# A depthwise convolution on TensorE: one wait per PSUM bank, turns written out, and three tap tables in place of two

### What is the reference?

```python
weight = codebook[_IDX] * _SIGNS            # 128 channels x 7 x 7
out = lax.conv_general_dilated(x, weight, window_strides=(1, 1), padding=((3, 3), (3, 3)),
                               feature_group_count=128) + bias[None, :, None, None]

x = x + _L0_conv_ref(_ln_c(x), ...)
t = _to_tokens(x)
t = t + _L0_ffn_ref(_ln_t(t), ...)          # 8 experts, 2 per token
x = _from_tokens(t, x)
x = x + conv(_ln_c(x), codebook, bias)      # the change is here
t = _to_tokens(x)
t = t + _L1_ffn_ref(_ln_t(t), ...)          # 8 experts, 2 per token, with a capacity
```

### What does the change do?

There is a third tap table. It lies where the buffers `y_in8` of the tail of the stage before lay, and GpSimd clears it once these are read; the clearing of `quad_all`, which lies there too, moves behind the last emptying. Group g uses table g modulo 3. TensorE's four turns are written out, and from the second turn on bank n waits for the emptying of bank n of the turn before. The third table's arrivals are counted on the semaphore `tapw_in` behind earlier counts, and two chains of VectorE's are likewise counted on semaphores that others have used. VectorE's loop over the turns stays.

```diff
@@ -156,6 +156,8 @@
 NCG = C // CG
 EDGE = KER // 2
 EDGES_IN, DOWN_IN = 32 * PAIRS, 16
+TOEPS = 3
+TOEP_SEMS = (("toep_in0", 0), ("toep_in1", 0), ("tapw_in", 16 * KER * KER))
 WEIGHT_PARTS = {4: range(0, 3), 6: range(3, 10), 7: range(10, 16)}
 DX = 2 * IMG - 1
 
@@ -283,6 +285,9 @@
         xn = arena.take(2, P, NBLK // 2)
         arena.at = phase
         toep = [arena.take(CG, 12, IMG) for _ in range(2)]
+        behind = arena.at
+        toep.append(arena.take(CG, 12, IMG))
+        arena.at = behind
         y_in8 = [arena.take(KB, 2, P) for _ in range(2)]
         assert arena.at <= front_end
 
@@ -470,12 +475,12 @@
 
             def load_toep(g):
 
-                if g >= 2:
-                    sp.wait_ge(sem("conv_done"), CG // 4 * (g - 1))
+                if g >= TOEPS:
+                    sp.wait_ge(sem("conv_done"), CG // 4 * (g - TOEPS + 1))
                 for y in range(4):
                     src = taps[:, CG * g:CG * g + CG].rearrange("i c a x -> i c (a x)")
-                    sp.dma_start(toep[g % 2][IMG * y:IMG * y + IMG, :, y + 1:y + 1 + KER].rearrange("p c a x -> p c (a x)"), src
-                                 ).then_inc(sem(f"toep_in{g % 2}"), 16)
+                    sp.dma_start(toep[g % TOEPS][IMG * y:IMG * y + IMG, :, y + 1:y + 1 + KER].rearrange("p c a x -> p c (a x)"), src
+                                 ).then_inc(sem(TOEP_SEMS[g % TOEPS][0]), 16)
 
             sp.wait_ge(sem("z_ready"), 8 * (PAIRS - 1))
             sp.wait_ge(sem("g2_ready"), 8 * PAIRS)
@@ -520,10 +525,10 @@
                     sp.wait_ge(sem("x2_ready"), CHUNKS + n - 1)
                 load_results(y_in8, f"y_in{n % 2}", CHUNKS // 2 + n, n % 2)
             sp.wait_ge(sem("taps_out"), 16 * IMG)
-            for g in range(2):
+            for g in range(TOEPS):
                 sp.wait_ge(sem("toep_zero"), g + 2)
                 load_toep(g)
-            for g in range(2, NCG):
+            for g in range(TOEPS, NCG):
                 load_toep(g)
 
 
@@ -685,6 +690,8 @@
             g.affine_select(out=next_less, in_=next_less, compare_op=ALU.not_equal, fill=1.0, base=P - 1,
                             pattern=[[-1, P]], channel_multiplier=1).then_inc(sem("hot_const"), 1)
             pool.wait_ge(sem("x2_ready"), CHUNKS + TAIL)
+            g.memset(toep[2].rearrange("p a b c -> p (a b c)"), 0.0).then_inc(sem("toep_zero"), 1)
+            pool.wait_ge(sem("x3_ready"), C // 4)
             g.memset(quad_all, 0.0).then_inc(sem("hot_const"), 1)
             pool.wait_ge(sem("hot_const"), 3)
 
@@ -972,16 +979,17 @@
 
             def channels(turn):
                 for n in range(8):
-                    s, cc = (n // 2) % 2, 4 * (n % 2)
+                    g, cc = 4 * turn + n // 2, 4 * (n % 2)
+                    s = g % TOEPS
                     if n % 2 == 0:
-                        pe.wait_ge(sem(f"toep_in{s}"), 64 * (2 * turn + n // 4 + 1))
-                    if not isinstance(turn, int):
-
-                        pe.wait_ge(sem("x3_ready"), 8 * turn)
+                        name, base = TOEP_SEMS[s]
+                        pe.wait_ge(sem(name), base + 64 * (g // TOEPS + 1))
+                    if turn:
+                        pe.wait_ge(sem("x3_ready"), 8 * (turn - 1) + n + 1)
                     for c in range(4):
                         chan = 32 * turn + 4 * n + c
                         dst = banks[n][:, P * c:P * c + P]
-                        src = xn[:, :, bass.ds(chan, 1), :].rearrange("p h c k -> p h (c k)")
+                        src = xn[:, :, chan:chan + 1, :].rearrange("p h c k -> p h (c k)")
                         w = toep[s].rearrange("p c a x -> p c (a x)")[:, cc + c]
                         t.matmul(dst, w[:, P:2 * P], src, start=True, stop=True)
                         dk = dst.rearrange("p (h b k) -> p h b k", h=2, k=KB)
@@ -993,7 +1001,8 @@
                                      skip_group_check=True)
                     m.then_inc(sem("conv_done"), 1)
 
-            repeat(pe, 0, NCG // 4, channels)
+            for turn in range(NCG // 4):
+                channels(turn)
 
 
             pe.wait_ge(sem("x3_ready"), C // 4)
@@ -1364,7 +1373,7 @@
         def _(dve):
             v = nc.vector
 
-            cst = Order(dve, sem("dve_const"), 0, 8)
+            cst = Order(dve, sem("dve_setup"), 0, 8)
             dve.wait_ge(sem("iotas"), 1)
 
             v.tensor_scalar(code_idx.bitcast(I32), code_idx.bitcast(I32), CODES - 1, None, ALU.bitwise_and
@@ -1534,7 +1543,7 @@
             def aside(n):
 
                 if n == 1:
-                    o = Order(dve, sem("dve_taps"), 0, 3)
+                    o = Order(dve, sem("dve_setup"), 0, 3, 8)
                     ti = tap_sign.bitcast(I32)
                     o.link(v.tensor_scalar(ti, ti, 1, None, ALU.bitwise_and))
                     o.link(v.tensor_copy(tap_sign, ti))
@@ -1908,7 +1917,7 @@
 
             def final_sum(turn, j):
                 n, u = FIN_RING * turn + j, j % 2
-                o = Order(dve, sem("dve_final"), n, 1)
+                o = Order(dve, sem("dve_router"), n, 1, NBLK // TURN4 * (5 + STAT_LINKS + RSQRT_LINKS) + 3)
                 dve.wait_ge(sem(FIN_SEMS[j][0]), 16 * (turn + 1 + FIN_SEMS[j][1]))
                 if not (isinstance(turn, int) and turn == 0 and j < 2):
                     dve.wait_ge(sem("fin_t_done"), n - 1)
```

### What did one profiled run look like?

The page is one execution under the profiler, slowest core; times in us unless marked ns, Lnnn a source line. Parts: engine busy times, 40 slices in busy tenths (PEclk is TensorE's granted clock), DMA queues, the critical chain, the costliest instruction groups (busy, mean ns, idle before and its releaser), DMA issues.

```text
span 2026.0 us, 35885 instructions
## 1 busy us (share of the span) xinstructions
PE 1696.1 (84%) x10285; PEld 1464.5 (72%) x10285; DVE 1186.8 (59%) x4520; ACT 783.2 (39%) x1711; POOL 897.2 (44%) x939
## 2 busy tenths in 40 slices
PE   6898898889999998999999964885497887777744
PEld 5787787778888987999998854885395555555532
DVE  4377578767667444777768866569893211111158
ACT  4323333233344443555555532012394333333312
POOL 3000001673377777777754450000005777777720
PEclk8999999899999999999999986998698989999965
DMA  4267545853788865767656645652101222222168
GB/s 148 63 118 116 107 87 116 166 116 95 175 199 197 212 183 151 215 206 214 206 180 184 187 134 127 129 140 87 44 2 41 64 65 66 65 63 65 53 226 287
DMA packets 263910, 268.42 MB, mean 132 GB/s; under 512 B 69460, under 2 KB 232079, under 8 KB 262588
## 3 DMA queue, kind: packets, MB, share of 16 engines
q1 hardware_dynamic: 201532, 198.41, 38.7%
q0 software_dynamic: 28416, 55.89, 9.1%
q10 hardware_dynamic: 33792, 12.06, 2.2%
HBM read 167.37 MB, written 89.67 MB: 127 GB/s over the span
## 4 chain that ended last, share of the span: by engine, by line
PE 50%; DVE 16%; POOL 15%; issue 10%; DMA 4%; ACT 2%; DVEq 2%; SPq 1%; POOLq 0%; ACTq 0%
PE zp L758 10%; POOL results L714 6%; POOL arena L700 6%; PE tp L900 6%; PE tp L910 4%; PE gp L1079 4%; PE gp L922 3%; PE zp L922 3%; PE tp L838 2%; PE zp L910 2%; DVE arena L1710 1%; PE zp L762 1%; PE gp L854 1%; DVE arena L1916 1%; PE zp L1050 1%
## 5 line engine op out<-in xcount | busy, mean ns | idle before, releaser
L636 POOL DMA_INDIRECT slots<-arena x256 | 255.1, 996 | 461.8 <-issue 437.3
L668 POOL DMA_INDIRECT results<-arena x304 | 304.3, 1001 | 161.8 <-DVE arena L1695 82.1
L700 POOL DMA_INDIRECT arena<-table,arena x160 | 153.3, 958 | 350.1 <-DVE arena L1872 301.6
L758 PE MATMUL zp<-arena 128*128 128x256 f32 x1024 | 236.2, 384 | 10.3 <-ACT arena L1134 10.0
L900 PE MATMUL tp<-arena 128*128 128x256 f32 x912 | 222.1, 380 | 0.7 <-issue 0.7
L758 PEld LDWEIGHTS zp<-arena 128*128 128x128 f32 x1024 | 193.6, 192 | 37.4 <-ACT arena L1134 11.7
L1221 ACT ACTIVATE arena<-tp 128x512 f32<-128x512 f32 x152 | 90.9, 598 | 268.6 <-PE tp L900 266.3
L1710 DVE SCALAR_TENSOR_TENSOR arena<-tp,arena 128x256 f32<-128x256 f32 x304 | 134.7, 481 | 99.3 <-PE tp L910 70.7
L1334 ACT ACTIVATE arena<-tp,arena 128x512 f32<-128x512 f32 x160 | 109.9, 687 | 179.1 <-PE tp L1063 179.0
L714 POOL DMA_INDIRECT results<-arena x160 | 156.7, 980 | 49.8 <-issue 48.1
L1897 DVE TENSOR_TENSOR arena<-zp,arena 128x512 f32<-128x512 f32 x40 | 27.7, 692 | 252.6 <-PE zp L1050 252.6
(11 more groups left out here) (289 smaller groups left out, 3160.4 us busy)
## 6 DMA issues: line engine op xcount, KB each, us to landing
arena<-in_L_ffn_W SPq DMA_DIRECT2D x304, 192.0 KB
arena<-results SPq DMA_DIRECT2D x56, 512.0 KB, 5.0
arena<-slots SPq DMA_DIRECT2D x152, 134.0 KB
arena<-taps SPq DMA_DIRECT2D x64, 224.0 KB, 4.6
table<-arena SPq DMA_DIRECT2D x4, 2144.0 KB
arena<-in_x SPq DMA_DIRECT2D x8, 1024.0 KB, 10.7
arena<-arena SPq DMA_DIRECT2D x128, 64.0 KB
arena<-in_x SPq DMA_DIRECT2D x16, 512.0 KB
```

The costliest lines, as they stand in the source:

```text
L636: g.indirect_dma_start(slots[r], bass.IndirectOffsetOnAxis(ap=slot[:, k, blk:blk + 1].bitcast(U32), axis=0), rows[:, blk, :], None, bounds ...
L668: g.indirect_dma_start(results, bass.IndirectOffsetOnAxis(ap=row_at[:, q:q + 1].bitcast(U32), axis=0), y_tiles[:, q, :], None, bounds_chec ...
L700: g.indirect_dma_start(quad_in[m][:, q, :], None, table, bass.IndirectOffsetOnAxis(ap=token_at[:, tile:tile + 1].bitcast(U32), axis=0)).th ...
L758: t.matmul(dst, wg[:, j, k, :], xs[c][:, :, k, 0:P], start=(k == 0), stop=False)
```

### How fast was the old version?

| | before |
|---|---|
| median of 3 runs | 2027.75 us |
| profiled execution, its own time | 2027.71 us |
| profiled execution, span | 2026.0 us |
| TensorE busy (PE) | 1696.1 us, 84% |
| VectorE busy (DVE) | 1186.8 us, 59% |
| GpSimd busy (POOL) | 897.2 us, 44% |
| ScalarE busy (ACT) | 783.2 us, 39% |
| granted TensorE clock, mean | 0.93 |

### What happened to the run time?

Run time went down by 1.0%.

| | before | after |
|---|---|---|
| median | 2023.16 us (5 runs) | 2004.15 us (5 runs, 2003.77 to 2008.42) |
| ratio | 1 | 0.9895, 95% interval 0.9878 to 0.9912 |
| profiled execution, span | 2026.0 us | 2002.0 us |
| first matmul of the convolution | 1241.10 us | 1238.77 us |
| VectorE's first emptying | 1246.72 us | 1243.52 us |

The kernel is faster by 1.05% by the ratio on record (interval 0.88% to 1.22%, that is some 18 to 25 us); the two medians alone give 0.94%. Two more runs of the kernel before, beside those known ahead of the change, moved its median from 2027.75 to 2023.16 us; between the medians lie 19.0 us. Between the two profiled executions lie 24.0 us: 19.94 in the convolution, 2.33 ahead of it and 1.73 behind it.

The account below looks back on a forecast made before the run. TensorE's pace in the convolution, 2.68 us a bank, was to bound it: 29 banks from the emptying begun at 1252.06 us, done at 1331.8 us, 19 us sooner, all reaching the kernel's end: 2009 us, range 2003 to 2017 us.

Parts of the forecast that it names:

- turn ends: Convolution, three turn ends: TensorE waits for the last bank of the turn to be emptied, 6.9 us in all.
- The sum: Convolution without gaps at 2.68 us a bank: the last emptying is done at 1331.8 us, 19 us sooner.
- the loss per cause: Convolution's gap split in three: waits at turn ends 6.9 us, half pace behind them 7 us, waits for taps 5.1 us.
- slow pace behind them: Behind each of three turn-end waits, TensorE at half pace for an estimated four channels: 2.4 us each, 7 us in all.
- late taps: Convolution, third group of each turn: TensorE waits for its taps, 5.1 us over four turns.
- The reason given for the late taps: Table reloaded only when its group is done; last transfer lands 5.05 us after issue, against 5.36 us of other-table work.
- The level: Whole kernel: forecast time of 2009 us, started from a median of 2027.75 us for the kernel before.
- The way to a slower kernel: Convolution's tap loads, issued more densely, delay one another: 13 at 8 us each, kernel near 2040 us; chance of slower 0.02.

### Why the prediction held in the saving and missed in its parts

**Main cause.** The convolution lost time to two waits, and the one hid a part of the other. TensorE waited at each of three turn ends for all eight banks of the turn to be emptied, and it waited for taps, because with two tables a load begins only when its group is done. The change removed both, and the convolution went from 109.75 to 89.81 us. Neither half does it alone: with the own-bank wait and two tables the convolution took 102.20 us (the kernel 0.9960 of before), with three tables and the old wait 100.41 us (0.9953), and with the turns written out alone the kernel took 1.0001 of before. Counted from VectorE's first emptying, the own-bank wait with written-out turns gave 104.13 - 96.56 = 7.6 us (and 7.2 us in the loop), and the whole change 19.1 us. Against the written-out turns alone (102.99 us) the own-bank wait gave 6.4 us, the third table 7.2 us and both 17.9 us, more than the 13.7 us of the two apart.

**The sum was right.** It was made from the pace: 2.68 us a bank, eight banks a turn, no gaps, hence 19 us. From the first emptying to the router's first transposes the traces give 104.13 - 85.06 = 19.07 us. TensorE was busy for 21.44 of 21.44 us in the middle turns.

**The step that failed was the loss per cause.** The prediction listed 6.9 us of turn ends, 7 us of slow pace behind them and 5.1 us of late taps, as three losses side by side, and had only the third group of each turn wait for its taps. By that list the own-bank wait alone would give about 14 us; it measured 7.6. The turn ends had been hiding loads: while TensorE stood still, taps landed. With these stops gone and two tables, every second group waited: the waits for taps rose from four with 5.1 us to nine with 8.4 us, and emptyings were late by 11.7 us in all. So the overlap of the two waits was left out. It did not show in the total only because the change has both halves. The hiding went one way: with three tables and the old wait, the turn ends kept their three waits of 6.9 us in all.

The reason given for the late taps was short as well. It set 5.05 us from the last issue to landing against 5.36 us of work in the other table, which would leave no wait. In the kernel before, the first group ends at 1249.20 us, four transfers are issued from 1249.22 us on, the last at 1250.55 us, and the table is used at 1255.64 us: 6.4 us, hence the wait of 1.10 us.

**Two terms were mis-sized.** The slow pace behind a turn end was put at four channels at half pace, 7 us in all. In the kernel before, VectorE's waits ahead of the later turns (4.66, 4.80 and 4.74 us, against 0.70 us within a turn) are 12.1 us too long and the next banks another 0.55 us; less 6.9 us of plain waiting that leaves 5.8 us. And the late taps cost more than their 5.1 us of waits: the four emptyings behind them were 6.3 us late. The errors cancelled, by luck. Nor do the three losses fill the gap that they were to fill: four turns of 27.44 us are 24.0 us longer than four of 21.44 us, and the three add to 19.0. The other 5 us are the slow first bank (5.62 us to its emptying) and the last emptying with the step to the transposes (2.01 us), which the change leaves; the 19 us had been worked out from the third bank on, and so did not count them.

The slow stretch is the clock's. In the kernel before, windows view, columns as earlier:

```profile
core 0: us, PE busy (x) PEld busy (x) DVE busy (x) ACT busy (x) POOL busy (x), PEclk, DMA share, GB/s
...
1270.45:1273.40 2.95, 2.95 (x15) 2.95 (x15) 0.00 (x0) 0.00 (x0) 0.00 (x0) 0.50 0.52 89
1276.00:1280.00 4.00, 4.00 (x38) 4.00 (x37) 2.94 (x13) 0.00 (x0) 0.00 (x0) 1.00 0.75 156
```

The granted clock is 0.50, that is 1.2 GHz, in a stretch behind the first turn end, and 1.00 a few us later. Ahead of it TensorE had stood still for 2.30 us, until 1268.92 us; the first two channels behind the stop still ran near full clock (0.94 from 1268.92 to 1270.40 us), so about two of the four channels were slow and not all. With the old wait kept, the clock twice stayed up at the first turn end, and there VectorE waited 3.24 us: by that the clock cost 1.4 to 1.6 us of the wait at each turn end of the kernel before, where the prediction had 2.4 for the slow pace.

**The level was off.** The predicted 2009 us started from 2027.75 us, the median of three runs. The same kernel's median was 2023.16 us over five runs and 2026.26 us over 22 others, so a term of some us of run-to-run spread was missing. How much of the miss is the level's stays open: from 2026.26 us the same saving would have given 2007.5 us. Against the five runs, the forecast saving of 18.75 us compares with 19.0 us between the medians, and the measured 2004.15 us lies 4.85 us under the forecast, near the low end of its range of 2003 to 2017 us. The two profiled executions differ by 24.0 us, but 4.06 us of that lie outside the convolution and are not shown to be the change's: with the written-out turns alone, at 1.0001 of before, the rest of the span was 1912.24 us, against 1912.19 us after the change and 1916.25 us before. And the kernel with the own-bank wait in the loop, whose code ahead of the convolution is that of the kernel before, began it at 1238.56 us instead of 1241.10 us. The profiled execution of the kernel before took 2027.71 us, 4.55 us over the median of its five runs.

**The way to a slower kernel did not come.** Denser loads were to delay one another; at 0.84 of the DMA engines' time in the middle turns none was late, and a transfer of taps landed 4.5 us after its issue (median), as before, where 8 us were feared.

### What carries over to other kernels?

One wait in a loop can hide another, as the turn ends hid loads here: the profile books time to the one that ends last, and what it books to each is not what removing each gives. Price such a change by the pace of the engine that would then never stop (here 2.68 us a bank), and price each half by the round that would bind next (here release, issue, landing and use of a table, 12.35 us for two groups against 10.72 us of matmuls).

The Trainium skill (page "Trainium Kernel Development and Optimization", section "Best Practices") advises to double-buffer so that transfers overlap with compute. The runs here, none of them with a single table, show where two buffers fell short: two tables with the own-bank wait left TensorE waiting for taps nine times, 8.4 us, while three left none.

### What did the runs show of the hardware that was not expected?

TensorE's clock fell behind a stop of some 2.3 us for the emptying at seven of nine turn ends: three of three before, two of three with three tables and the old wait, two of three with the turns written out alone; at the other two VectorE waited 3.24 us instead of 4.36 to 4.87 us. Behind the shorter stops for taps, up to 1.5 us with the own-bank wait and two tables, it did not fall: the granted clock of that kernel was 1.00 from 1247 to 1343 us, with all nine stops in that stretch. What decides between the seven turn ends and the two, no run shows. And the first bank of the convolution, always behind an idle stretch of 41 us, was ready for emptying 4.64 to 5.67 us after its first matmul. The Trainium skill (page "TensorE: Matmul & The Clock Gate", section "What's actually happening") says that the number of matmuls that run at half clock at a start varies between runs of one kernel. The traces agree, of six kernels whose first bank is the same twelve matmuls: the granted clock was 0.50 from 1241.10 to 1246.10 us in the kernel before and from 1238.77 to 1242.10 us after the change. This is worth about 1 us here, in either direction, and no change should be given credit for it.
